# Leaving out thirteen idle TensorE products and laying the step order anew in a fused two-layer kernel

## The diff under test

The six "keep" steps (2, 1, 4, 2, 3 and 1 products) are left out, and every chain has new numbers in TIMES. No step but "keep" is added or removed, and the code of the steps is unchanged. The numbers of the chains that are cut here move in the same manner.

```diff
--- before.py
+++ after.py
@@ -71,52 +71,52 @@
...
 WARMS = [12, 0, 7]
-KEEPS = [2, 1, 4, 2, 3, 1]
+KEEPS = []
 TIMES = {
-    "weights": [19, 20, 36, 37, 38, 39, 55, 57, 58, 59, 64, 65, 66, 67, 72, 74, 76, 80, 85, 90, 92, 93, 104, 112, 114,
-        116, 122],
...
-    "conv0": [13, 14, 17, 18, 22, 24, 25, 28, 33, 34, 43, 49, 52, 53, 56, 60],
...
-    "kv1": [82, 83, 99, 117, 126, 128, 136, 144],
-    "conv1": [100, 101, 103, 106, 107, 110, 121, 125, 132, 133, 140, 153, 155, 156, 158, 159],
...
+    "weights": [19, 26, 27, 28, 34, 35, 46, 48, 51, 54, 62, 63, 64, 65, 66, 70, 72, 75, 79, 89, 90, 91, 102, 104, 111,
+        117, 119],
...
+    "conv0": [12, 13, 14, 15, 20, 21, 30, 31, 36, 37, 38, 40, 45, 49, 55, 60],
...
+    "kv1": [59, 80, 81, 99, 118, 123, 131, 143],
+    "conv1": [97, 98, 100, 105, 106, 112, 114, 122, 129, 130, 136, 145, 146, 148, 153, 154],
...
-    "gates": [141, 143, 149, 150, 170, 175, 190, 196, 208, 214, 217, 239, 246, 248, 267, 268, 272, 278, 296, 308, 318,
-        321, 339, 340],
-    "ups": [142, 147, 167, 171, 186, 187, 191, 209, 218, 219, 236, 244, 247, 249, 270, 284, 287, 301, 303, 310, 328,
-        332, 345, 346],
...
-    "downs": [172, 179, 184, 200, 201, 210, 227, 228, 240, 250, 260, 263, 273, 283, 288, 298, 300, 311, 319, 333, 342,
-        350, 351, 356],
-    "keeps": [12, 29, 46, 115, 397, 398],
-    "router0": [87, 98, 105, 108, 111, 118, 119, 123, 124, 135],
...
-    "unit0": [211, 215, 222, 232, 251, 257, 258, 262, 269, 297, 309, 314, 324],
...
+    "gates": [138, 139, 140, 165, 170, 178, 196, 198, 204, 214, 215, 233, 248, 250, 254, 260, 266, 269, 303, 306, 307,
+        318, 329, 343],
+    "ups": [141, 142, 158, 166, 171, 183, 197, 203, 211, 225, 232, 241, 249, 251, 262, 274, 281, 282, 309, 311, 316,
+        334, 336, 347],
...
+    "downs": [161, 167, 179, 184, 187, 191, 216, 223, 234, 242, 252, 253, 263, 273, 275, 295, 304, 305, 320, 335, 339,
+        348, 349, 352],
+    "keeps": [],
+    "router0": [86, 96, 103, 107, 110, 115, 116, 120, 121, 134],
...
+    "unit0": [192, 193, 200, 220, 226, 238, 240, 258, 265, 296, 297, 301, 325],
```

More of the change, by code:

```diff
@@ L73 @@
 WARMS = [12, 0, 7]
-KEEPS = [2, 1, 4, 2, 3, 1]
+KEEPS = []
 TIMES = {
-    "weights": [19, 20, 36, 37, 38, 39, 55, 57, 58, 59, 64, 65, 66, 67, 72, 74, 76, 80, 85, 90, 92, 93, 104, 112, 114,
-        116, 122],
-    "lows": [73, 75, 79, 81, 89, 91, 96, 97],
-    "consts": [77],
-    "onehot": [48],
[12 rows of a table removed]
-    "mask": [205],
-    "ternary": [189, 207, 229, 233, 237, 243, 245, 254, 255, 256, 259, 279, 291, 294],
-    "gates": [141, 143, 149, 150, 170, 175, 190, 196, 208, 214, 217, 239, 246, 248, 267, 268, 272, 278, 296, 308, 318,
-        321, 339, 340],
-    "ups": [142, 147, 167, 171, 186, 187, 191, 209, 218, 219, 236, 244, 247, 249, 270, 284, 287, 301, 303, 310, 328,
-        332, 345, 346],
[L99 to L102, removed]
-    "downs": [172, 179, 184, 200, 201, 210, 227, 228, 240, 250, 260, 263, 273, 283, 288, 298, 300, 311, 319, 333, 342,
-        350, 351, 356],
-    "keeps": [12, 29, 46, 115, 397, 398],
[14 rows of a table removed]
+    "weights": [19, 26, 27, 28, 34, 35, 46, 48, 51, 54, 62, 63, 64, 65, 66, 70, 72, 75, 79, 89, 90, 91, 102, 104, 111,
+        117, 119],
+    "lows": [67, 71, 73, 78, 84, 88, 94, 95],
+    "consts": [82],
+    "onehot": [76],
[12 rows of a table added]
+    "mask": [194],
+    "ternary": [195, 199, 218, 219, 224, 246, 247, 276, 277, 279, 280, 286, 291, 292],
+    "gates": [138, 139, 140, 165, 170, 178, 196, 198, 204, 214, 215, 233, 248, 250, 254, 260, 266, 269, 303, 306, 307,
+        318, 329, 343],
+    "ups": [141, 142, 158, 166, 171, 183, 197, 203, 211, 225, 232, 241, 249, 251, 262, 274, 281, 282, 309, 311, 316,
+        334, 336, 347],
+    "highs": [150, 152, 162, 173, 180, 185, 205, 209, 217, 235, 236, 244, 256, 257, 264, 283, 293, 298, 312, 313, 322,
+        340, 342, 350],
+    "act_lows": [151, 156, 172, 174, 182, 186, 207, 210, 228, 237, 243, 245, 259, 261, 268, 284, 294, 299, 314, 323,
+        324, 341, 344, 351],
+    "downs": [161, 167, 179, 184, 187, 191, 216, 223, 234, 242, 252, 253, 263, 273, 275, 295, 304, 305, 320, 335, 339,
+        348, 349, 352],
+    "keeps": [],
[14 rows of a table added]
 }
```

## What the kernel has to compute

```python
# layer 0 mixer: per head, products of 8x8 channels, a causal convolution over 256, then a product with q
kv = jnp.einsum('bhil,bhjl->bijhl', k_, v_)
y = jnp.fft.irfft(jnp.fft.rfft(kv, n=fft_size) * kernel_f, n=fft_size)[..., :L]
out = jnp.einsum('bijhl,bhil->bjhl', y + kv * D[None, None, None, :, None], q_)
...
# layer 0 feed-forward: a router chooses 8 of 64 experts, all 8 groups are computed
scores = jax.nn.softmax(x @ gate_w.T, axis=-1)
topk_w, topk_idx = jax.lax.top_k(scores, TOP_K)
soft = jax.nn.softmax(jnp.where(flat == 0, NEG_INF, flat), axis=-1)
xg = x[:, None, :] + jnp.einsum('ngi,ghi->ngh', soft, mask_up_w)
a = jax.nn.silu(jnp.einsum('ngh,gih->ngi', xg, gate_proj_w)) * jnp.einsum('ngh,gih->ngi', xg, up_proj_w)
y = jnp.einsum('ng,ngh->nh', scalar, jnp.einsum('ngi,ghi->ngh', a, down_proj_w))
...
x = x + jnp.tanh(g_xattn[0]) * _L0_xattn_ref(ctx_2048, ctx_2048, _layernorm(x, axis=-1), ...)
x = x + jnp.tanh(g_ffn[0]) * _L0_ffn_ref(_layernorm(x, axis=-1), ...)
x = x + jnp.tanh(g_xattn[1]) * _L1_xattn_ref(_layernorm(x, axis=-1), ctx_2048, mask_BxS2_bk0)
x = x + jnp.tanh(g_ffn[1]) * _L1_ffn_ref(_layernorm(x, axis=-1), ...)   # ternary weights, squared relu
```

## Baseline

| what | value |
|---|---|
| time, median of 3 runs | 226.64 us (226.64 to 227.57) |
| profiled execution, its own time | 227.44 us |
| its span in the profile | 225.7 us |
| TensorE (PE) busy | 214.5 us (95%) |
| VectorE (DVE) busy | 174.6 us (77%) |
| ScalarE (ACT), GpSimd (POOL) busy | 104.9 us, 109.4 us |
| idle products of "keep" (line 756) | 13 products, 26 records, 3.8 us busy |

### One profiled run, no edit

How to read it: one execution, slowest core, us unless ns; L and a number is a source line. 1 busy time by engine, 2 the same in 40 slices (tenths; PEclk the granted TensorE clock), 3 DMA queues, 4 the chain that set the end, 5 groups by cost and what they waited for, 6 DMA issues and landing times.

```text
span 225.7 us, 4801 instructions
## 1 busy us (share of the span) xinstructions
PE 214.5 (95%) x1688; PEld 208.0 (92%) x1688; DVE 174.6 (77%) x440; ACT 104.9 (46%) x219; POOL 109.4 (48%) x138
## 2 busy tenths in 40 slices
PE   7899899797999999999999999999999999999796
PEld 7798898697899999999999999999999999997696
DVE  4569999999979898678989735985538845786985
ACT  2411359684241453446254724436834454725652
POOL 3579952698049945422261489562034322324430
PEclk9999999999699999999999999999999999999999
DMA  5599865000031211821002013000410110001011
GB/s 183 137 331 279 265 181 177 3 3 0 1 138 42 69 29 56 283 92 47 28 0 76 22 46 92 6 23 2 143 46 7 50 64 4 0 0 49 0 48 51
DMA packets 18809, 17.33 MB, mean 77 GB/s; under 512 B 3808, under 2 KB 16736, under 8 KB 18784
## 3 DMA queue, kind: packets, MB, share of 16 engines
q1 hardware_dynamic: 16528, 16.83, 24.4%
q10 hardware_dynamic: 2256, 0.18, 0.9%
HBM read 15.90 MB, written 1.11 MB: 75 GB/s over the span
## 4 chain that ended last, share of the span: by engine, by line
PE 55%; DVE 20%; POOL 11%; issue 9%; ACT 2%; DMA 1%; SPq 0%; DVEq 0%; POOLq 0%; ACTq 0%
PE bank L908 18%; PE bank L929 8%; PE bank L742 5%; PE bank L985 4%; PE bank L969 4%; PE bank L913 3%; POOL tern_tmp L1578 3%; POOL val L1586 3%; PE bank L789 3%; DVE xn L1276 2%; PE bank L791 2%; PE bank L790 2%; DVE stats L1236 2%; DVE prod L1297 2%; DVE prod L1302 2%
## 5 line engine op out<-in xcount | busy, mean ns | idle before, releaser
L908 PE MATMUL bank<-xt,w_split 128*128 128x256 f32 x528 | 75.9, 284 | 0.1
L908 PEld LDWEIGHTS bank<-xt,w_split 128*128 128x128 f32 x528 | 69.5, 192 | 0.3 <-ACT soft_t L994 0.3
L1586 POOL TENSOR_TENSOR val<-val,share 128x512 f32<-128x512 f32 (+1 forms) x24 | 30.2, 1269 | 35.0 <-ACT val L1149 35.0
L929 PE MATMUL bank<-d_split,a_t 128*128 128x256 f32 x264 | 35.1, 285 | 0.0
L929 PEld LDWEIGHTS bank<-d_split,a_t 128*128 128x128 f32 x264 | 32.9, 192 | 0.1
L1623 POOL TENSOR_TENSOR fold<-prod 128x512 f32<-128x512 f32 x16 | 20.8, 1299 | 17.6 <-DVE att L1316 16.0
L994 ACT ACTIVATE a_t<-val 128x512 fp32r<-128x512 f32 (+1 forms) x24 | 14.2, 592 | 26.8 <-DVE val L1453 19.7
L913 PE MATMUL bank<-soft_t,m_stack 128*128 128x256 f32 x96 | 25.9, 283 | 0.0
L1149 ACT ACTIVATE val<-bank 128x512 f32<-128x512 f32 (+1 forms) x24 | 13.4, 562 | 23.0 <-PE bank L913 16.5
L1458 DVE TENSOR_TENSOR a_t<-val,a_t 128x512 fp32r<-128x512 f32 (+1 forms) x24 | 17.8, 745 | 7.2 <-ACT a_t L994 6.9
L627 POOL TENSOR_TENSOR kv<-ctx_ext 128x640 f32<-128x640 f32 x15 | 19.4, 1305 | 3.2 <-ACT ctx_ext L994 2.0
(11 more groups left out here) (166 smaller groups left out, 433.8 us busy)
## 6 DMA issues: line engine op xcount, KB each, us to landing
toe<-lag_rows SPq DMA_DIRECT2D x3, 512.0 KB, 9.1
share<-share_rows SPq DMA_DIRECT2D x16, 96.0 KB, 2.9
ring<-in_down_p SPq DMA_DIRECT2D x2, 704.0 KB, 5.1
ctx<-in_ctx_rows SPq DMA_DIRECT2D x2, 512.0 KB, 5.0
ring<-in_gate_p SPq DMA_DIRECT2D x2, 512.0 KB, 6.7
ring<-in_up_p SPq DMA_DIRECT2D x2, 512.0 KB, 6.4
share<-share_rows SPq DMA_DIRECT2D x8, 128.0 KB, 3.1
share<-share_rows SPq DMA_DIRECT2D x4, 224.0 KB, 2.8
```

Source lines behind the costliest of these rows:

```text
L908: pe.matmul(dst, w_split[:, w, kt, pb, t * P:(t + 1) * P], xt[half][:, kt, pa, cols], start=i + kt + pa + pb == 0, stop=False)
L929: last = pe.matmul(psum(("sum", r))[:, k * L:(k + 1) * L], a_t[:, n % 2, pa, here], d_split[:, t, pb, :], start=t + k + j == 0, stop=t == ...
L1586: pool.tensor_tensor(here, here, share[:, k, 0:w, :], ALU.mult).then_inc(shared, 1)
```

## Timing with the edit

Run time went up by 1.3%.

| kernel | median, us | all executions, us | ratio to before (95% interval) |
|---|---|---|---|
| before | 227.05 | 226.64 to 227.57 (4) | |
| changed | 232.41 | 228.36, 231.71, 233.10, 233.64 | 1.013 (1.0067 to 1.0193) |

The change makes the kernel slower by 5.4 us in the median of all executions. The ratio leaves out the two executions that lie more than 1.5% above the fastest of the kernel; here the spread is itself part of the result, since it goes with the mean granted clock of TensorE: 1.0 in the execution of 228.36 us, 0.985 in that of 231.71, 0.978 in the other two. The profile is of the execution of 233.64 us (span 231.9 us).

What follows compares the result with a forecast made beforehand. DVE nearly full to about 65 us, then PE full to about 200 us; only the preparation and layer 1's tail could move the end. 226.64 − 0.67 (idle products) − 0.6 (clock dip) = 225.4 us, range 223.6 to 228.2.

Steps and rivals of the forecast that it cites:

- The cost of the idle products: Preparation: two pieces in the chain of waits, at 11.3 and 19.4 us; leaving them out takes at most 0.67 us off.
- the last four: Idle products at 223 us (0.89 us), after the last real product; no store waits for them, so leaving them out gives nothing.
- the full stretch: About 65 to 200 us, PE full: an order moving PE work about inside it neither gains nor loses.
- The dip of the clock behind the wait for the first router's choice: Preparation: two convolutions laid into that wait may remove the dip; about a third of its 1.7 us counted, 0.6 us gain.
- The strongest way to the other side: Without idle products the clock falls at another thin place, as behind 40 to 45 us: +2.5 us, near 228.5 us; slower 0.27.

## Afterwards

### Why the prediction was wrong

**The main cause.** The new order is what makes the kernel slower, not the loss of the idle products, and it does so in two ways. One is a cost that does not hang on the clock. With the old preparation, its idle products included, and only the loop and tail in the new order the kernel took 228.36 to 228.50 us at a mean granted clock of 1.0, where the kernel before, run beside it, took 226.29 to 226.51 us, so about 2 us lie in the loop and the tail; the changed kernel, too, took 228.36 us in its one execution at that clock. The other is time at half clock: the changed kernel's median of 232.41 us lies 4 us above that execution, while the kernel before loses about 1 us at its lower level (227.44 us at a mean clock of 0.992 against 226.37 us at 1.0). This part comes with the new preparation. With only the preparation in the new order none of nine executions had a mean clock of 1.0, and the kernel took 229.73 us, 2.4 us more than the kernel before, run beside it; with only the loop and tail new the mean clocks were 1.0 and 0.992, as before. With the idle products left out of the old order alone the kernel took 226.11 us against 227.24 us, and with all of them put back into the new order it took 228.67 to 232.41 us. The four executions of the changed kernel spread over 5.3 us, so the shares of the 5.4 us are rough.

**The cost of the idle products: right.** The prediction took at most 0.67 us off for them and nothing for the last four. At equal clock the old order without them takes 0.3 to 0.4 us less (226.08 against 226.37 us at a mean clock of 1.0, 227.03 against 227.44 us at 0.992, medians of executions run side by side). The last four are indeed off the path: from the end of the last real product to the end of the span it is 2.7 us with them (225.7 − 223.02) and without them (231.9 − 229.20).

**That an order which moves PE's work inside the full stretch neither gains nor loses: wrong.** The full stretch is the loop of feed-forward chunks, from about 65 to 200 us, where PE is always busy. The prediction put it at nothing, and gave the tail behind it no term in its sum without a reason; together they cost about 2 us, of which the trace shows 1.2 us in the loop and 0.45 us in the tail. In the old order PE had no idle time above 0.15 us between 66 and 200 us; a new order can uncover waits there. It did: with the new loop PE stood idle for 0.81 + 0.18 us ahead of the turns (transpositions on PE) of the third and fourth router's choice. The third choice was ready by then, but the new order puts the two sums of the ternary weights into the banks that these turns write to, and DVE read the sums only behind both choices. Moving the turns on PE alone does not mend that: laid behind twelve down products, they no longer waited, but PE waited 0.68 us for another step soon after; the time at a mean clock of 1.0 fell by 0.4 to 0.7 us, and the loop became no shorter (135.3 against 135.2 us).

**The dip of the clock behind the wait for the first router's choice, counted as a gain of 0.6 us: wrong in sign.** The prediction saw two convolutions laid into the wait for the first router's choice and took the wait to be shorter. The convolutions did run there (PE was busy until 55.75 us), but the choice came later as well: DVE ended it (L1413) at 57.8 instead of 56.1 us, so that PE waited 2.06 instead of 1.21 us. Behind that wait the half clock lasted for about 10 us instead of 3.4 us in the profiled execution, and its mean clock was 0.978 instead of 0.992, a loss of 5.1 instead of 1.8 us of PE's work. The traces of DVE show most of why the choice was late. DVE was busy for 39.1 of the 40 us from 20 to 60 us in the kernel before, so what it loses early it does not make up. In the changed kernel the third load of gate weights was waited for in PE for 1.63 instead of 0.25 us, and DVE waited 0.81 us (at 24.42 us) for the split of these weights, where it had no such wait; another 0.4 us it lost in the first 10 us, where the two orders are alike. So the router's statistics began at 45.51 instead of 44.11 us, which is 1.4 of the 1.7 us. (This is read from two profiles; no run put only these weights back.)

The size of the dip was off as well: the prediction put its 1.7 us of lost PE work wholly on the chain, but the kernel before is only 1.1 us faster at a mean clock of 1.0 than at 0.992 (226.37 against 227.44 us).

**The strongest way to the other side was named with the wrong mechanism.** It had the clock fall at another thin place because the idle products were missing, and 228.5 us. The idle products do not hold the clock here: with them the old order had a mean clock of 1.0 in 23 of 49 executions, without them in 8 of 10; put back into the new order, they left it at 228.7 to 232.4 us. The range ended at 228.2 us, for want of a case in which the order both uncovers waits in the loop and stretches the time at half clock.

**What brings the half clock on.** Seven of the ten profiles have such a stretch in the preparation, and in each it begins 0.1 to 2 us behind the end of a wait of PE. The wait was of 1.21 us in the kernel before and 1.20 us where only the loop and tail were new, of 2.06 us in the changed kernel, of 2.05 us where only the preparation was new, of 1.65 and 2.26 us where only its first or second half was, and of 2.86 us where the wait for the first router's choice had been filled with nine idle products. In the Trainium skill, the page "TensorE: Matmul & The Clock Gate" describes under "HAM oscillation — how this bites in real kernels" a kernel whose PE falls to half clock at each wait for a transfer, and reckons the penalty as half of the throttled time. The traces agree on the size: the profiled execution of the changed kernel, which was at half clock for about 10 us and lost 5.1 us by its mean clock, has a span of 231.9 us, and its execution at a mean clock of 1.0 a span of 226.6 us, 5.3 us less. For the short stretch of the kernel before they do not: 3.4 us at half clock cost 1.1 us of time, less than half of it.

**What stays open.** A wait does not bring the half clock on each time: the old order without idle products waits 1.66 us for the router's choice, the new order with them 1.64 us for the gate weights and 1.43 us for the choice, and both kept the full clock in the profiled execution. PE's idle times of the preparation (10 to 60 us) sum to 7.5 us in the changed kernel, 4.5 us before and 6.0 us in the old order without idle products, so the sum does not order the kernels by their clock. The new preparation brings more half clock by both its halves (228.0 and 228.2 us with one half new, against 226.59 us for the kernel before, run beside them), and not by the same wait: with only the second half new DVE waited 1.49 us for a result of GpSimd ahead of normalising x, where it waited 0.19 us in the old order without idle products. Which single steps do it was not settled.

### What to carry to other kernels

An order of steps for several engines is also an order for the engine that is nearly full: look where each step falls in DVE's queue before counting PE's gaps as filled. A stretch in which PE shows no waits is not free of them; they are covered by the order, and each reordering has to cover them anew. Where output banks are dealt out in the order of the steps, a reordering also changes which step has to wait for which read. Idle products laid into a tuned kernel should be tried without: here leaving them out was worth 0.1 to 0.2% at equal clock, and the new order that came with it lost more than that.

### What the runs showed of the hardware

The same program takes 228.36 to 233.64 us, longer as the mean granted clock is lower (1.0 to 0.978), and the other kernels here have such levels too: before, 226.3 to 226.8 us at 1.0 and 227.0 to 227.9 us at 0.992. Two kernels should be compared at equal mean clock as well as by their medians: the 2 us of the new loop and tail show only so. This does not serve every kernel: with only the first half of the preparation new, executions at 0.992 took from 226.22 to 228.32 us. Thirteen idle products did not raise the share of executions at full clock (5 of 14 with them, 8 of 10 without, run side by side).
